# A feed-forward gate computed with its columns as the loaded operand and turned back by small transposes, and a table product placed ahead of a shared block

### Which function is being tuned?

```python
def _L0_ffn_ref(x, gate_w, gate_b, sw1, sb1, sw2, sb2, w1, b1, w2, b2):
    t = x.reshape(-1, Dm)                                   # 2048 x 256, layer-normed
    shared = _gelu(t @ sw1 + sb1) @ sw2 + sb2               # the shared block
    probs = jax.nn.softmax(t @ gate_w + gate_b, axis=-1)    # the gate: 8 experts
    topk_p, topk_i = jax.lax.top_k(probs, K)                # K = 2
    combine = jnp.zeros((T, E), t.dtype).at[jnp.arange(T)[:, None], topk_i].set(topk_p)
    h = _gelu(jnp.einsum('td,edf->etf', t, w1) + b1[:, None, :])
    y = jnp.einsum('etf,efd->etd', h, w2) + b2[:, None, :]
    routed = jnp.einsum('te,etd->td', combine, y)
    return (routed + shared).reshape(Bb, Ss, Dm)
```

### What was edited?

The gate's 16 columns (8 high, 8 low) become the loaded operand and 512 tokens are streamed, so that the logits of four slabs come out as 16 rows of 512 tokens. ScalarE copies them to SBUF and four transposes of 16x128 turn them back into the layout used before. Chunks 0 to 2 are made within the norm loop (after slabs 6, 10 and 14), chunk 3 behind it. In a second part the table's product stands ahead of the second chunk of the shared block on TensorE, VectorE's cuts of that chunk stand behind its table and weight arithmetic, and ScalarE's two Exp stand ahead of that chunk's Gelu.

```diff
-            def gate_logits(s):
-                if s == 0:
+            def gate_rows(cc):
+                toks = slice(cc * BANK, (cc + 1) * BANK)
+                if cc == 0:
                     pe.wait_ge(gate_lo_ok, 1)
-                pe.wait_ge(norm.lo_ok, s + 1)
-                toks = slice(s * P, (s + 1) * P)
-                both = p_gate[:, s * 2 * E0:(s + 1) * 2 * E0]
+                pe.wait_ge(norm.lo_ok, 4 * cc + 4)
+                wait(pe, gate_copied, cc - 1)
                 for k in range(K):
-                    pe.matmul(both, x_hi[:, k, toks], gate_cut[:, k, :], start=k == 0, stop=False,
+                    pe.matmul(p_rows[cc][0:2 * E0, :], gate_cut[:, k, :], x_hi[:, k, toks], start=k == 0, stop=False,
                               skip_group_check=True)
-                    mm = pe.matmul(both[:, 0:E0], x_lo[:, k, toks], gate_hi[:, k, :], start=False,
+                    mm = pe.matmul(p_rows[cc][0:E0, :], gate_hi[:, k, :], x_lo[:, k, toks], start=False,
                                    stop=k == K - 1, skip_group_check=True)
-                if s == S - 1:
+                mm.then_inc(gate_made, 1)
+
+            def turn_gate(cc):
+                pe.wait_ge(gate_copied, cc + 1)
+                for s in range(4 * cc, 4 * cc + 4):
+                    mm = pe.transpose(p_gate[:, s * 2 * E0:(s + 1) * 2 * E0], gate_t[:, s * P:(s + 1) * P],
+                                      c["ident"][0:2 * E0, 0:2 * E0])
+                if cc == CH - 1:
                     mm.then_inc(logits_made, 1)
...
             def beside(s):
-                if s >= 3:
-                    gate_logits(s - 3)
+                if s in (6, 10, 14):
+                    gate_rows((s - 6) // 4)
+                if s in (11, 15):
+                    turn_gate((s - 11) // 4)
 
             norm.tensor(pe, beside)
-            for s in range(S - 3, S):
-                gate_logits(s)
+            gate_rows(CH - 1)
+            for cc in range(2, CH):
+                turn_gate(cc)
             for m in range(K):
                 hidden(0, m)
             count_places()
             for b in range(2):
                 output(0, b)
+            make_table()
             for m in range(K):
                 hidden(1, m)
-            make_table()
...
+                if s in (8, 12):
+                    copy_gate((s - 8) // 4)
                 if s in (4, 7, 12):
                     cut((4, 7, 12).index(s))
 
+            def copy_gate(cc):
+                act.wait_ge(gate_made, cc + 1)
+                act.copy(gate_t[:, cc * BANK:(cc + 1) * BANK], p_rows[cc][0:2 * E0, :]).then_inc(gate_copied, 1)
+
             norm.scalar(act, beside)
+            for cc in range(2, CH):
+                copy_gate(cc)
...
             for e in range(3, 5):
                 cut(e)
+            act.wait_ge(top_ok, 2)
+            act.activation(shifted[:], shifted[:], ACT.Exp).then_inc(exped, 1)
+            act.activation(weight[1][:], weight[1][:], ACT.Exp).then_inc(exped, 1)
             for m in range(K):
                 gelu(1, m)
             cut(5)
-            act.wait_ge(top_ok, 2)
-            act.activation(shifted[:], shifted[:], ACT.Exp).then_inc(exped, 1)
-            act.activation(weight[1][:], weight[1][:], ACT.Exp).then_inc(exped, 1)
...
             lanes(2)
             lanes(3)
-            for m in range(K):
-                cut_hid(1, m)
             dve.wait_ge(table_made, 1)
...
             dve.tensor_tensor(weight[1][:], weight[1][:], weight[0][:], ALU.mult).then_inc(weight_ok, 1)
+            for m in range(K):
+                cut_hid(1, m)
```

More of the change, by code:

```diff
@@ L811, in build_ffn0 @@
         p_gate, p_tab = p_t, p_y
+        p_rows = [p_y, p_hid[0], p_y, p_hid[1]]
         stats.open(sp)
@@ L815, in build_ffn0 @@
             norm = Norm(sp, c, h, stats.mv, x_hi, x_lo, False, p_out + [p_h, p_x], whole=True, room=el)
+            gate_t = el.sb("gate_t", [2 * E0, T])
         with ExitStack() as middle:
@@ L834, in build_ffn0 @@
         gate_hi_ok, gate_lo_ok = sp.sem("gate_hi_ok"), sp.sem("gate_lo_ok")
+        gate_made, gate_copied = sp.sem("gate_made"), sp.sem("gate_copied")
         logits_made, top_ok, exped = sp.sem("logits_made"), sp.sem("top_ok"), sp.sem("exped")
```

### What does the profiler show before the change?

How to read it: one execution, slowest core, us unless ns; L and a number is a source line. 1 busy time by engine, 2 the same in 40 slices (tenths; PEclk the granted TensorE clock), 3 DMA queues, 4 the chain that set the end, 5 groups by cost and what they waited for, 6 DMA issues and landing times. The chain is left out here.

```text
span 1486.5 us, 26237 instructions
## 1 busy us (share of the span) xinstructions
PE 1337.3 (90%) x9072; PEld 1162.3 (78%) x9072; DVE 927.8 (62%) x1983; ACT 637.9 (43%) x1177; POOL 492.7 (33%) x423
## 2 busy tenths in 40 slices
PE   6899999999697884589999847999999999999996
PEld 5689999998586773478887735888888888888885
DVE  4667888889786555758777875454444444445442
ACT  2344444444234441224445343554544444454542
POOL 4300000000014663400000024666655566666653
PEclk9999999999857998599999977999999999999998
DMA  4000000000133225100000052555544444444432
GB/s 135 18 9 15 9 15 8 0 1 1 61 140 103 86 86 159 52 15 1 2 2 2 1 202 58 117 107 109 113 104 101 99 99 102 103 102 100 105 53 29
DMA packets 51479, 97.45 MB, mean 66 GB/s; under 512 B 8705, under 2 KB 35842, under 8 KB 48962
## 3 DMA queue, kind: packets, MB, share of 16 engines
q0 software_dynamic: 29088, 45.91, 16.1%
q1 hardware_dynamic: 22306, 50.42, 10.4%
HBM read 68.12 MB, written 28.18 MB: 65 GB/s over the span
## 5 line engine op out<-in xcount | busy, mean ns | idle before, releaser
L1994 POOL DMA_INDIRECT out<-f_y,f_slot_i x128 | 212.0, 1656 | 184.8 <-ACT f_y L2114 157.4
L1985 POOL DMA_INDIRECT f_rows<-xn_rows,f_slot_i x128 | 138.1, 1079 | 61.2 <-issue 34.7
L2154 DVE TENSOR_TENSOR f_hid<-f_p_value,f_silu 128x512 f32<-128x512 f32 x128 | 88.2, 689 | 100.5 <-PE f_p_value L71 100.4
L71 PE MATMUL f_p_y<-f_w_hi,f_hid_hi 128*128 128x256 f32 x512 | 149.4, 292 | 0.0
L2103 ACT CAST f_hid_hi<-f_hid 128x512 fp32r<-128x512 f32 x128 | 79.4, 621 | 154.9 <-DVE f_hid L2154 154.9
L71 PE MATMUL f_p_y<-f_w_lo,f_hid_hi 128*128 128x256 f32 x512 | 143.3, 280 | 0.0
L71 PE MATMUL f_p_y<-f_w_hi,f_hid_lo 128*128 128x256 f32 x512 | 143.2, 280 | 0.0
L2159 DVE TENSOR_TENSOR f_hid_lo<-f_hid,f_hid_hi 128x512 fp32r<-128x512 f32 x128 | 88.7, 693 | 69.8 <-ACT f_hid_hi L2103 67.2
L910 POOL MEMSET f_tri_f<- 128x128 f32 x1 | 0.2, 204 | 329.3 <-POOLq L119 329.3
L71 PEld LDWEIGHTS f_p_y<-f_w_hi,f_hid_hi 128*128 128x128 f32 x512 | 96.2, 188 | 4.4 <-ACT f_y L2114 1.6
L71 PEld LDWEIGHTS f_p_y<-f_w_hi,f_hid_lo 128*128 128x128 f32 x512 | 97.0, 189 | 0.0
(11 more groups left out here) (391 smaller groups left out, 4009.3 us busy)
## 6 DMA issues: line engine op xcount, KB each, us to landing
f_w<-in_f_w SPq DMA_DIRECT2D x16, 1024.0 KB, 5.3
f_w<-in_f_w SPq DMA_DIRECT2D x16, 512.0 KB, 5.0
f_w_raw<-in_f_w SPq DMA_DIRECT2D x9, 512.0 KB, 5.3
a_w_raw<-in_a_w SPq DMA_DIRECT2D x8, 256.0 KB, 2.6
xn_rows<-f0a_ln_xn SPq DMA_DIRECT2D x4, 512.0 KB, 6.2
f_x_hi<-y_rows SPq DMA_DIRECT2D x8, 256.0 KB, 5.3
f_x_lo<-y_rows SPq DMA_DIRECT2D x8, 256.0 KB, 5.7
xn_rows<-router_ln_xn SPq DMA_DIRECT2D x4, 512.0 KB, 3.4
```

What stands on the lines that cost most here:

```text
L71: mm = pe.matmul(out, lhs, rhs, start=first and n == 0, stop=last and n == len(pairs) - 1)
L1985: pool.indirect_dma_start(out=rows[cc][:, q, :], out_offset=None, in_=rows_d, in_offset=slots(e, HALF * cc + q)).then_inc(rows_in[cc], 16)
L1994: pool.indirect_dma_start(out=out_rows, out_offset=slots(e, b), in_=y[cc][:, q, :], in_offset=None, compute_op=ALU.add).then_inc(added[b], 16)
L2154: dve.tensor_tensor(hid[f % 2][:], p_value[f % 2][:], silu[f % 2][:], ALU.mult)\
```

### What were the times without the change?

| what | value |
|---|---|
| median of the runs | 1493.1 us |
| the profiled execution's own time | 1488.22 us |
| its span | 1486.5 us |
| mean granted TensorE clock | 0.945 |
| granted clock, 405 to 422 us (norm loop and gate) | 0.50 |
| granted clock, 434 to 440 us | 0.50 |
| granted clock, 440 to 446 us | 0.72 |
| gate products of the norm loop | 32 + 32 |
| slab to slab in the norm loop, TensorE | 1.19 us |
| a pair of slab transposes, start to next start, low clock | 0.34 us |
| ScalarE copy of 128x512 out of the accumulator | 0.58 us |
| ScalarE Gelu of 128x512 (two for a half chunk) | 0.69 us each |
| ScalarE cut of one expert's weights, 128x1024 | 1.05 us |
| first cut of gathered rows on VectorE starts at | 453.72 us |

### What happened to the run time?

Change in run time: -0.16%.

The changed kernel takes 1488.8 us (median of 22 runs, 1486.3 to 1491.9); the kernel before, run beside it, 1491.8 us (22 runs, 1488.3 to 1493.9). The ratio is 0.9984, with a 95% interval of 0.9977 to 0.9991: 2.4 us faster, between 1.3 and 3.4 (the two medians differ by 3.0; the text goes by the ratio). The runs of one kernel scatter by more than that, so a single profile can't show the total: the profiled execution of after has a span of 1487.1 us, that of before 1486.5. The traces are read here stage by stage, from one common mark: the start of VectorE's first normalisation in this feed-forward, 401.75 us in the trace before and 400.93 us in the one after, at the same instruction of both.

The account below looks back on a forecast made before the run. Each stage was taken to wait for one chain, norm loop to first expert tile, with TensorE pacing the norm loop. 1493.1 less about 1.7 (gate about 0.6, the rest table) gave 1491.4 us, range 1488.2 to 1494.2.

Parts of the forecast that it names:

- the gate's 0.6: Norm loop and its tail: net gain about 0.6 us, from a loop some 2 us shorter and a longer tail.
- The table's step: Table product ahead of the shared chunk: table read about 2.2 us earlier, tile loop starting 1 to 2 us earlier, gate included.
- The mis-sized term: VectorE's wait between last lanes and table: only the table's last quarter remains, so it is read about 2.2 us earlier.
- The step that failed: Norm loop: wide gate products relieve TensorE, so the loop follows VectorE and ScalarE and ends some 2 us earlier.
- the tail: From the last low cut to the logits' reading: grows from 2.4 us to about 3.8 us, with products at half clock.

Follow-up runs that it names:

- the new order alone: Old narrow gate kept; the table's product, the second shared chunk's cuts and the two Exp moved, against the kernel before: 1489.9 us, ratio 0.9987.

### Why was the prediction right in its sum and wrong in its parts?

The forecast was 1.7 us less, from 0.6 us for the gate and the rest for the table; measured are 2.4 us (1.3 to 3.4). The cause of the gain is the table's new place (its product ahead of the shared chunk, and with it the chunk's cuts and the two Exp moved): with that alone the kernel took 0.9987 of the time before (0.9975 to 0.9998), with the new gate alone 1.0004 (0.9992 to 1.0015). That the sum came near is in part luck: the changed kernel's trace shows about the 1.0 us that the table was to give at the first tile and 0.04 of the gate's 0.6, and the timed gain is larger than what the trace explains.

**The table's step held, with a smaller gain at the table and less eaten after it.** The step said that VectorE, done with the lanes, waits for the table because a shared chunk stands ahead of it on TensorE, and that with the table first it is read 2.2 us earlier, with 1 to 2 us left at the first tile, gate included. Measured from the first normalisation, the table is read 1.54 us earlier (43.78 against 45.32) and the first tile's rows are cut 1.0 us earlier (50.97 against 51.97). The mis-sized term is the wait left after the lanes: 2.05 us, where the forecast left about 1.4. The eight products of the last quarter can't start before the lanes end, and they run at a granted clock of 0.50, some 0.21 us apart, where in the kernel before they ran at 0.96 and 0.11 us apart; so TensorE turns from the table to the chunk 1.85 us after the lanes' end. What follows was named in the forecast: the shared chunk on TensorE, its Gelu and a weight cut on ScalarE, its two cuts on VectorE, all ahead of the first tile. The trace shows ScalarE and VectorE almost level. ScalarE's cut of the gathered rows, behind the Gelu and a weight cut of 1.04 us, ends 0.07 us after VectorE's cuts of the chunk, and 0.04 us later VectorE starts on these rows. With the table's new place alone ScalarE was last too, by 0.15 us. By these times, taking the extra work from one of the two alone should gain next to nothing; that wasn't tried.

**The step that failed is the gate's: "the loop should then follow VectorE and ScalarE and end some 2 us earlier".** The forecast took TensorE's 0.85 us of narrow gate products a slab off the norm loop. It left out that VectorE is itself held: two of its normalisations take 1.94 and 2.29 us instead of 0.40, 3.4 us too long together, while GpSimd cuts weights. In the kernel before this hid behind TensorE's 1.19 us a slab; once TensorE was quick, it was what the loop waited for, and the loop ended at 18.33 us from its first normalisation (18.27 before). With the new gate alone it ended at 17.92 and the logits were read 0.46 us earlier than before, which was gone at the first scatter. Moving GpSimd's cuts behind the loop shows both halves. With the new gate the loop then ends 2.8 us earlier, at 15.52. With the old gate it ends at 18.27 as ever. So the gate's form is worth 2.8 us of loop, but only without those stalls. Moved behind the loop the same cuts held two steps of the expert choice (0.29 us each) for 1.49 and 2.34 us, and the gain was gone again: the table was read at 44.45 us (43.78 in the changed kernel), and the time was 0.9992 of before (0.9981 to 1.0003). A place where they hold up nothing wasn't tried.

The Trainium skill's page "SBUF — State Buffer", section "Who interferes with whom", says that VectorE and GpSimd share one pair of SBUF ports, that a VectorE instruction contends for it with a GpSimd instruction that reads SBUF when it has two SBUF inputs or runs in a two-port mode, which a `tensor_scalar` can enter, and that whoever issues first keeps the pair for its whole instruction while the other is blocked. The traces agree: the normalisations (a `tensor_scalar`) and the comparison and product of two SBUF tiles are held to the end of GpSimd's cut, while beside such a cut the low cuts and logit sums, with one of their two inputs in the accumulator, keep their 0.42 and 0.29 us and a `tensor_reduce` its 0.29. The mode of the normalisations is not in the profile.

**A second miss, on the tail, made up for most of the first.** The forecast priced what follows the last low cut (four wide products, a copy, four transposes) at 3.8 us, at half clock. It took 2.28 us, against 2.38 before; the granted clock was 1.0 by then, and the products start 0.24 us apart, not 0.44. So the logits were read at 20.61 us from the first normalisation, against 20.65 before: 0.04 us earlier in place of 0.6. The higher clock also made the first shared chunk 1.8 us shorter (3.1 us against 4.9), and TensorE then stood idle for 2.25 us until the choice was made. A gain on TensorE is lost there, because VectorE's choice is the chain.

**What stays open.** The traces of the whole change and of the new order alone show 1.0 and 0.9 us at the first tile; the timed runs give 2.4 (1.3 to 3.4) for the whole change and 1.9 (0.3 to 3.7) for the new order alone. The intervals of the two overlap, and the smaller one holds 1.0. Whether more is gained behind the first tile can't be read from single profiles: in the one of the changed kernel the lead of 1.0 us over before is gone by the last scatter (175.26 us from the first normalisation against 175.15), after 1.2 us were lost at one tile whose products ran at half clock, while the new order alone still leads by 0.8 us there (174.33). In the profiled run of the new gate alone, the slowest of its twelve, TensorE still ran at a granted clock of 0.50 in the first tiles (0.93 before), and the loop came out 4.0 us behind the kernel before. So a stretch at half clock in the tile loop can cost a run more than the whole change gives it. Whether the kernels differ in how often that happens, which could make up the rest of the timed gain, is not shown.

### What carries over to other kernels?

An in-order engine that another engine waits for should do the awaited product first and the filler work behind it; what such a swap is worth is the old wait less the one that remains behind the product's own last input (2.05 us here, a quarter of the product at half clock), and the filler comes back as work ahead of the next stage, on every engine that it passes through. Before an engine's work is lightened, look at the second engine in the loop for instructions much longer than their kind: an instruction held by another engine shows as busy, not as waiting, and it sets the new pace. Moving such a conflict helps only if it lands where the held engine isn't the chain.

### What did the runs show of the hardware?

With the gate's wide form the granted clock is a little higher, and no gain in time could be measured from it: over the timed runs the mean granted clock has a median of 0.945 with the new gate alone and 0.943 before, at times that can't be told apart. Within one kernel the two do go together: of the 35 runs of the kernel before, the fastest took 1485.9 us at 0.949, the slowest 1496.3 us at 0.939. The windows view gives for a stretch its length, the busy time of PE, PEld, DVE, ACT and POOL with the number of instructions, the granted clock, the DMA share and GB/s. The kernel before, while TensorE makes narrow gate products and transposes without a gap:

```profile
412.00:422.00 10.00, 10.00 (x52) 10.00 (x51) 5.62 (x12) 5.03 (x10) 4.56 (x3) 0.50 0.92 298
```

The changed kernel, at its third and fourth group of wide products:

```profile
417.00:421.00 4.00, 3.20 (x18) 1.41 (x16) 1.20 (x4) 2.57 (x7) 2.37 (x1) 0.90 0.78 208
```

The first stretch is at the lower level, 1.2 GHz, throughout, with TensorE recorded as busy for 10.00 of 10.00 us; the second, with 3.20 of 4.00 us busy, is mostly at 2.4 GHz. A stretch that shows TensorE as full isn't for that reason a stretch at full clock.
